# Routing of a mixture-of-experts layer in two halves of 16 images, with a table region per expert and pieces fetched by row

## The chip, the cores and the metric

One core of a Trainium2 chip runs the whole program. The metric is the device time of one execution in microseconds; the lower the better. The kernel before takes 896.27 us, the median of three runs.

## The reference, cut to what matters

32 images of 96 x 96 pixels become 36 patch tokens each, to which a class token and 77 text tokens are joined: 32 x 114 = 3648 tokens of 192 channels. One attention layer follows, inside each image, and then a feed-forward layer with a shared expert (each token) and 8 routed experts (each token goes to its best two).

```python
h = concat([tokens(x), txt], axis=1)                  # (32, 114, 192)
h = h + attn(layernorm(h))
flat = layernorm(h).reshape(-1, 192)
scores = sqrt(softplus(flat @ gate_w))                # (3648, 8)
_, indices = top_k(scores + gate_bias, 2)
weights = take(scores, indices); weights /= clip(weights.sum(-1), 1e-6)
combine = zeros((3648, 8)).at[arange, indices].add(weights)
y = expert(flat, w1s, w2s, w3s)                       # 192 -> 768 -> 192
out_e = expert_e(flat, w1[e], w2[e], w3[e])           # 8 experts
h = h + y + einsum('etd,te->td', out_e, combine)
```

## The kernel before, in words

The program is written by hand for five engines, with semaphores; the order of the work on each engine is the order in which its code stands. It has three stages.

**Embedding**: patches are transposed and multiplied, the tokens are stored into `h`.

**Attention**: a loop over groups `g` of 4 images (`G = 4`, `NG = 8`), software-pipelined. In turn `g` VectorE normalises group `g + 1`, takes statistics of `g + 2`, normalises for the feed-forward layer group `g - 2` (`normalise`, L1175, after GpSimd's `rstd`, L528), prepares the next expert's weights (`scales`, `unit_lo`, L1154 and L1159), and adds the context of group `g - 1` (L1295), whose statistics follow (`group_stats`). SP stores the normalised rows of group `g - 2` into `xrows` and `h` into `acc` in HBM (`store_rows`). TensorE makes the gate logits of group `g - 3` (L966, L967), ACT writes them into `logits` (L744). TensorE's loop has one turn more than VectorE's, in which the last gate logits are made.

**Feed-forward**: positions `c` of 256 rows each (`BW`, two sub-blocks `SUB` of 128). The positions 0 to 12 (`PA = 13`) are blocks of tokens through the shared expert, 13 to 48 (`PR = 36`) are blocks of routed tokens, each through one expert, and the last two are again shared. A position is a `step(c)` of three thirds (`ND = 3`) on TensorE: `up_third` (L1045 to L1049), `down_third` of the position before (L1065 to L1067), and after the second up-third `row_transposes(c + 1)` (L1026). Each third gives 128 x 512 hidden values: ACT applies silu (L801), VectorE clamps and multiplies (L1486, L1490), ACT makes the fp16 high part `hhi` (L810), and the low part `hlo` is made for the first `HEAD = 4` positions by GpSimd (`low_third`, L564 and L565) and later by VectorE (L1502). A clamp of third n waits until the low part of third n - 2 is made, and a down-third waits for its own. ACT evacuates a position's output (`y_evac`, L790) into `ysb`, whose two buffers come free when the accumulation of the position two before has landed (`y_done`). GpSimd issues that accumulation into `acc`: `add_shared` (L572) for shared positions, `add_routed` (two indirect DMAs, L588) for routed ones.

**Routing** lies between. After the last logits VectorE computes, with instructions each of which waits for the one before (`link`), the softplus (exp on ACT, L776), the root by Newton steps, the best two experts, the weights, the ranks of each token within its expert (two products on TensorE with a triangular matrix and with ones, L1081 and L1082), the cumulated counts over the 32 images (`tiles_before`), the blocks per expert, and each token's slot in a table. In the trace the softplus stands ahead of the first expert product; the rest is laid between the thirds of positions 0 to 3. All of it works on 32 images x 8 experts = 256 columns. Then GpSimd, after its last `low_third`, scatters (token number, weight) of each image and rank into `slot_table` in HBM: 64 indirect DMAs of 114 rows (L620), after each eighth one `add_shared`. It waits for all of them and reads the table back (L627) into `ids`; with it the rows of the first routed blocks are gathered from `xrows` (`gather_rows`, copy L596 and two indirect DMAs L602) and VectorE scales `yscale`.

```python
for t in range(NS):
    for k in range(TOPK):
        pool.indirect_dma_start(out=slot_table, ...).then_inc(ids_out, 16)
    if t % 4 == 3 and c < PA - 2:
        add_shared(c)
        c += 1
pool.wait_ge(ids_out, 16 * NS * TOPK)
pool.dma_start(ids..., slot_table...).then_inc(ids_in, 16)
```

## Time and profile before

| what | value |
|---|---|
| median of 3 runs | 896.27 us (lowest 896.17) |
| profiled execution | 897.43 us |
| its span, first to last instruction | 895.4 us |
| TensorE busy, share of the span | 712.0 us, 80% |
| VectorE busy | 545.0 us, 61% |
| ACT busy | 413.7 us, 46% |
| GpSimd busy | 431.6 us, 48% |
| mean granted TensorE clock | 0.892 |

All durations come from the one profiled execution, whose own time is 897.43 us. Times within it are microseconds from the start of its span. PE is TensorE, DVE VectorE, POOL GpSimd. "idle before <- releaser" is the idle time of the engine ahead of an instruction and what ended it. Memory names are those of the program; most small buffers share one tile called `arena`.

### The profile page before, as it was taken

What the parts mean: (1) busy time and instruction counts of PE and PEld (TensorE: products, weight loads), DVE (VectorE), ACT (ScalarE), POOL (GpSimd) and SP (SyncE); (2) the same over time, 40 slices, a digit from 0 to 9 for tenths busy, and PEclk for the clock granted to TensorE, in tenths of its full rate; (3) what the DMA queues carried; (4) which work ended last, traced back from release to release, by engine and by line L of the source; (5) the groups of instructions that cost most, each with busy time, mean ns of one, the idle gap of its engine ahead of it and who ended that gap; (6) DMA issues with size and microseconds to landing.
All of it is one profiled execution on the core that took longest, in us unless ns stands there. A gap on an engine that the chain in (4) does not pass through costs nothing. (4 is left out here: it accounts for less than half of the span.)

```text
span 895.4 us, 18708 instructions
## 1 busy us (share of the span) xinstructions
PE 712.0 (80%) x6102; PEld 629.3 (70%) x6103; DVE 545.0 (61%) x1056; ACT 413.7 (46%) x713; POOL 431.6 (48%) x424
## 2 busy tenths in 40 slices
PE   3884557777674887997709999999999999999992
PEld 2773345566563676886608989888888888888892
DVE  2236565555555899974506776666667666666672
ACT  2242566665751333453304555444545555455551
POOL 3014344443320355888863555555555555555541
PEclk9886677777865999999959999999999999999997
DMA  9813234444442012222122222222222222222325
GB/s 226 202 32 97 77 95 119 114 131 134 142 127 72 25 31 33 43 34 30 11 36 52 31 42 41 41 46 42 46 42 41 42 44 41 41 41 42 59 32 148
DMA packets 52108, 61.00 MB, mean 68 GB/s; under 512 B 7867, under 2 KB 44423, under 8 KB 52007
## 3 DMA queue, kind: packets, MB, share of 16 engines
q1 hardware_dynamic: 31991, 40.59, 16.1%
q0 software_dynamic: 20080, 19.92, 14.6%
q8 instruction: 23, 0.38, 0.2%
q14 instruction: 14, 0.11, 0.0%
HBM read 42.49 MB, written 19.84 MB: 70 GB/s over the span
## 5 line engine op out<-in xcount | busy, mean ns | idle before, releaser
L588 POOL DMA_INDIRECT acc<-arena x72 | 125.4, 1741 | 134.3 <-DMA acc<-arena 99.8
L1502 DVE SCALAR_TENSOR_TENSOR arena<-arena,bscale 128x512 f16<-128x512 f32 x141 | 106.0, 752 | 137.6 <-ACT arena L810 137.3
L1045 PE MATMUL banks<-arena,W 128*128 128x256 f16 x612 | 168.9, 276 | 21.4 <-DVE arena L1474 10.6
L810 ACT ACTIVATE arena<-arena,bscale 128x512 f16<-128x512 f32 x153 | 110.3, 721 | 157.5 <-DVE arena L1490 157.5
L1046 PE MATMUL banks<-arena,W 128*128 128x256 f16 x612 | 168.5, 275 | 0.0
L1047 PE MATMUL banks<-arena,W 128*128 128x256 f16 x612 | 168.3, 275 | 0.0
L1048 PE MATMUL banks<-arena,W 128*128 128x256 f16 x612 | 168.2, 275 | 0.0
L1049 PE MATMUL banks<-arena,W 128*128 128x256 f16 x612 | 168.1, 275 | 0.0
L1065 PE MATMUL banks<-W,arena 128*128 (+1 forms) x612 | 151.7, 248 | 13.1 <-ACT arena L790 9.6
L1067 PE MATMUL banks<-W,arena 128*128 (+1 forms) x612 | 151.6, 248 | 0.0
L1066 PE MATMUL banks<-W,arena 128*128 (+1 forms) x612 | 151.5, 248 | 0.0
L801 ACT ACTIVATE arena<-banks,bscale 128x512 f32<-128x512 f32 x153 | 104.6, 684 | 97.6 <-PE banks L1049 97.6
L1486 DVE TENSOR_SCALAR arena<-banks,bscale 128x512 f32<-128x512 f32 x153 | 123.3, 806 | 10.7 <-PE banks L1049 10.3
L1490 DVE SCALAR_TENSOR_TENSOR arena<-arena 128x512 f32<-128x512 f32 x153 | 107.7, 704 | 17.6 <-ACT arena L801 0.7
L602 POOL DMA_INDIRECT arena<-xrows,arena x72 | 76.3, 1060 | 40.6 <-POOL arena L596 29.6
L620 POOL DMA_INDIRECT slot_table<-pairs,arena x64 | 79.3, 1239 | 19.5 <-issue 19.5
L1045 PEld LDWEIGHTS banks<-arena,W 128*128 (+1 forms) x612 | 60.5, 99 | 32.4 <-DVE arena L1490 9.8
L1065 PEld LDWEIGHTS banks<-W,arena 128*128 128x128 f16 x612 | 60.2, 98 | 18.4 <-ACT arena L790 7.1
L1047 PEld LDWEIGHTS banks<-arena,W 128*128 (+1 forms) x612 | 60.5, 99 | 7.6
L1048 PEld LDWEIGHTS banks<-arena,W 128*128 (+1 forms) x612 | 60.4, 99 | 7.7
L1049 PEld LDWEIGHTS banks<-arena,W 128*128 (+1 forms) x612 | 60.4, 99 | 7.3
L1046 PEld LDWEIGHTS banks<-arena,W 128*128 (+1 forms) x612 | 60.6, 99 | 5.7
(224 smaller groups left out, 1226.7 us busy)
## 6 DMA issues: line engine op xcount, KB each, us to landing
arena<-in_L_ffn_w SPq DMA_DIRECT2D x16, 384.0 KB, 3.2
arena<-in_L_ffn_w SPq DMA_DIRECT2D x32, 192.0 KB, 4.0
arena<-in_L_ffn_w SPq DMA_DIRECT2D x8, 576.0 KB, 5.4
arena<-xrows SPq DMA_DIRECT2D x14, 256.0 KB, 2.7
W<-in_x SPq DMA_DIRECT2D x6, 576.0 KB, 9.4
acc<-arena POOLq DMA_DIRECT2D x15, 192.0 KB, 4.2
out<-acc SPq DMA_DIRECT2D x1, 2496.0 KB, 10.0
xrows<-arena SPq DMA_DIRECT2D x8, 308.0 KB
```

The lines of the kernel that those rows point to most:

```text
L588: pool.indirect_dma_start(out=acc, out_offset=IO(sidx[:, SUB * q + u:SUB * q + u + 1], 0), in_=ysb[:, q, u, :], in_offset=None, compute_op ...
L810: act.activation(hhi[:, r, :], act_h[:, n_of(c, r) % 2, :], ACT.Copy, scale=bscale[:, 3, ds(c + 2 * i, 1)]).then_inc(hhi_ready, 1)
L1045: pe.matmul(dst, hi, xT[:, q, 0, :], start=True, stop=False)
L1046: pe.matmul(dst, hi, xT[:, q, 1, :], start=False, stop=False)
L1047: pe.matmul(dst, lo, xT[:, q, 0, :], start=False, stop=False)
L1048: pe.matmul(dst, tails, xT[:, q, 2, :], start=False, stop=False)
L1049: mm = pe.matmul(dst, tails, xT[:, q, 3, :], start=False, stop=True)
L1065: pe.matmul(dst, hhi[:, r, cols], hi, start=first, stop=False)
L1066: pe.matmul(dst, hlo[:, r, cols], hi, start=False, stop=False)
L1067: mm = pe.matmul(dst, hhi[:, r, cols], lo, start=False, stop=last)
L1486: dve.tensor_scalar(act_h[:, q, :], banks[:, 2 + q, 0:HW_], bscale[:, 1, p], bscale[:, 2, p], ALU.min, ALU.max).then_inc(clamp_ready, 1)
L1490: dve.scalar_tensor_tensor(act_h[:, q, :], act_s[:, q, :], SILU_LIMIT, act_h[:, q, :], ALU.min, ALU.mult).then_inc(hid_ready, 1)
```

## The change

The routing is done twice, each time for 16 images (`HT = 16`, 128 columns), with shared scratch buffers that move in the arena.

First half (images 0 to 15, whose logits are there after group 6's turn begins): on VectorE the magnitudes stand at the end of turn `g = 6`, softplus and root at the end of `g = 7`, the best two, mask and weights at the end of `g = 8`, ranks, cumulated counts and slots at `g = 9`. TensorE makes the rank products of the first half behind its whole attention loop (`rank(vc_bank("r"))`). ACT's exp stands in turn 7.

Second half: where the whole routing stood, on 128 columns; the rank products stand in position 1 in place of 2.

So that the first half's slots are known before the second half's counts, each expert has a region of its own of `ROWS_E = 30` table rows of 128 slots; the table grows from 9216 to 32768 entries, is filled by two DMAs in place of one, and a slot is the place in the table itself. VectorE works out which 72 of the 256 rows are used (`table_rows`), and GpSimd fetches these pieces of 128 entries by an indirect DMA, one row to a partition (`idrows`). TensorE transposes them in position `ID_STEP = 11` behind the row transposes, VectorE copies the indices out of the bank (`ids_ready`) and scales `yscale` there.

On GpSimd the scatters of images 0 to 3 stand ahead of the first `low_third`, those of images 4 to 15 one image behind each `low_third`, and those of 16 to 31 after the head, with one `add_shared` after two images. The last `add_shared` calls stand behind the first gathers.

```diff
@@ gpsimd
+            def scatter(t):
+                for k in range(TOPK):
+                    pool.indirect_dma_start(out=slot_table, out_offset=IO(pidx.bitcast(U32)[0:T, k, t:t + 1], 0),
+                                            in_=pairs[0:T, t, k, :], in_offset=None).then_inc(ids_out, 16)
+            pool.wait_ge(idz_out, 16 * TABLE_FILLS)
+            pool.wait_ge(slots_ready, 1)
+            for t in range(4):
+                scatter(t)
             pool.wait_ge(btab_shared, 1)
             for c in range(HEAD):
                 for r in range(ND):
                     low_third(c, r)
+                    scatter(4 + ND * c + r)
                 if c >= 1:
                     add_shared(c - 1)
-            pool.wait_ge(slots_ready, 1)
-            pool.wait_ge(idz_out, 16)
+            assert 4 + ND * HEAD == HT
+            pool.wait_ge(slots_ready, 2)
             c = HEAD - 1
-            for t in range(NS):
-                for k in range(TOPK):
-                    pool.indirect_dma_start(out=slot_table, out_offset=IO(pidx.bitcast(U32)[0:T, k, t:t + 1], 0),
-                                            in_=pairs.bitcast(I32)[0:T, t, k, :], in_offset=None).then_inc(ids_out, 16)
-                if t % 4 == 3 and c < PA - 2:
+            for t in range(HT, NS):
+                scatter(t)
+                if t % 2 and c < PA - 3:
                     add_shared(c)
                     c += 1
-            assert c == PA - 2, c
+            assert c == PA - 3, c
+            pool.wait_ge(idx_ready, 1)
             pool.wait_ge(ids_out, 16 * NS * TOPK)
-            pool.dma_start(ids.bitcast(I32), slot_table.rearrange("(p b) a -> p b a", p=128)).then_inc(ids_in, 16)
-            pool.wait_ge(ids_in, 16)
+            pool.indirect_dma_start(out=idrows[0:NSUB, :], out_offset=None,
+                                    in_=slot_table.rearrange("(r c) a -> r (c a)", c=128),
+                                    in_offset=IO(rowidx.bitcast(U32)[0:NSUB, 0:1], 0)).then_inc(ids_in, 16)
+            pool.wait_ge(ids_ready, 1)
@@ tensor
+            def rank(bank):
+                pe.matmul(banks[0:T, bank, 0:HR], before[0:T, 0:T], mask16[0:T, :], start=True, stop=True)
+                pe.matmul(banks[:, bank, HR:2 * HR], ones16[0:T, :], mask16[0:T, :], start=True, stop=True
+                          ).then_inc(rank_done, 1)
+            pe.wait_ge(mask_ready, 1)
+            rank(vc_bank("r"))
...
                 if c == RANK_STEP:
-                    pe.wait_ge(mask_ready, 1)
-                    pe.matmul(banks[0:T, RANK_BANK, 0:NR], before[0:T, 0:T], mask16[0:T, :], start=True, stop=True)
-                    pe.matmul(banks[:, RANK_BANK, NR:2 * NR], ones16[0:T, :], mask16[0:T, :], start=True, stop=True
-                              ).then_inc(rank_done, 1)
+                    pe.wait_ge(mask_ready, 2)
+                    rank(RANK_BANK)
+                if c == ID_STEP and type(i) is int:
+                    pe.wait_ge(ids_in, 16)
+                    for k in range(2):
+                        mm = pe.transpose(banks[:, ID_BANK, k * NSUB:(k + 1) * NSUB],
+                                          idrows[0:NSUB, k:256:2], identf[0:NSUB, 0:NSUB])
+                    mm.then_inc(ids_full, 1)
@@ scalar
+                if g == 7:
+                    act.wait_ge(e_abs, 1)
+                    act.activation(rt[1][0:T, :], rt[0][0:T, :], ACT.Exp).then_inc(e_exp, 1)
@@ vector, in the loop over g
+                if g == 6:
+                    dve.wait_ge(tr_free, TRNO["gate", 3] + 1)
+                    magnitudes(0)
+                if g == 7:
+                    dve.wait_ge(e_exp, 1)
+                    softplus_ratio()
+                    softplus_square()
+                    softplus_series(6, 1)
+                    softplus_sum(0)
+                    root_guess()
+                    for _ in range(3):
+                        root_step()
+                if g == 8:
+                    dve.wait_ge(gate_in, 48)
+                    root_end()
+                    best_at(0)
+                    best_one(0, first)
+                    best_score(0, 0, first)
+                    best_at(0)
+                    best_one(0, second)
+                    mask()
+                    best_score(0, 1, second)
+                    weights(0)
+                if g == 9:
+                    dve.wait_ge(w_lo, NE + 1)
+                    ranks(0)
+                    tiles_before(1, 8)
+                    half_end(0)
+                    slots_of_experts(region)
+                    slots_of_tokens(0, first)
+                    slots_of_tokens(1, second)
+                    table_places(0)
@@ vector, table rows and the position loop
+            def table_rows():
+                link(dve.tensor_scalar(blk.bitcast(I32)[:, 1, 0:1], pcol.bitcast(I32)[:, 0:1], SUB.bit_length() - 1, None,
+                                       ALU.logical_shift_right))
+                dve.tensor_copy(blk[:, 0, 0:1], blk.bitcast(I32)[:, 1, 0:1])
+                dve.tensor_copy(blk[:, 0, 1:2], pcol.bitcast(I32)[:, 0:1])
+                dve.memset(jump[:, 0:1], 0.0)
+                link(dve.tensor_scalar(jump[:, 1:NE], nblk[:, 0:NE - 1], -float(SUB), float(ROWS_E), ALU.mult, ALU.add))
+                link(dve.tensor_scalar(chosen, start, blk[:, 0, 0:1], None, ALU.is_le))
+                link(dve.tensor_tensor(chosen, chosen, jump, ALU.mult))
+                link(dve.tensor_reduce(blk[:, 0, 2:3], chosen, axis=AX.X, op=ALU.add))
+                link(dve.tensor_tensor(blk[:, 0, 2:3], blk[:, 0, 2:3], blk[:, 0, 1:2], ALU.add))
+                dve.tensor_copy(rowidx.bitcast(U32)[:, 0:1], blk[:, 0, 2:3]).then_inc(idx_ready, 1)
...
+            for c in range(HEAD + (NE + 1) // ND, PA):
+                for r in range(ND):
+                    third(c, r)
+                    if (c, r) == (ID_STEP, 1):
+                        dve.wait_ge(ids_full, 1)
+                        dve.tensor_copy(ids[:, :], banks[:, ID_BANK, 0:NSUB]).then_inc(ids_ready, 1)
+                        dve.tensor_tensor(yscale[:, PA:PA + PR, :], bscale[:, 4, PA:PA + PR].unsqueeze(2)
+                                          .to_broadcast([128, PR, SUB]),
+                                          banks[:, ID_BANK, NSUB:2 * NSUB].rearrange("p (b s) -> p b s", s=SUB), ALU.mult
+                                          ).then_inc(yscale_ready, 1)
@@ sync
-            sp.wait_ge(const_ready, 12)
-            sp.dma_start(slot_table.rearrange("(p b) a -> p (b a)", p=128), empty[:, :]).then_inc(idz_out, 16)
+            sp.wait_ge(const_ready, 13)
+            fill = TABLE_ROWS // TABLE_FILLS
+            for k in range(TABLE_FILLS):
+                sp.dma_start(slot_table.rearrange("(p b) a -> p b a", p=128)[:, k * fill:(k + 1) * fill, :],
+                             empty.rearrange("p (b a) -> p b a", a=2)).then_inc(idz_out, 16)
```

Of VectorE, around the last normalisation for the feed-forward layer (L1175 before, L1220 now). Before, the statistics of the last group stand directly ahead of it, and behind it the copy of the tail channels, then the scale tables:

```order
L1295 SCALAR_TENSOR_TENSOR h<-banks,arena,h 114x192 x4
L1166 BN_STATS arena<-h 114x6 x4
L1170 BN_AGGR arena<-arena 114x2 x4
L1175 TENSOR_SCALAR arena<-h,arena 114x192 x4
L1262 COPY arena<-arena 114x4x64
L1305 TENSOR_SCALAR d<-winv 128x9
L1306 TENSOR_SCALAR d<-wscale 128x9
```

Now the last rows of the 23 that stand between the statistics and it, and the first of the 27 behind it (L1386 reads the rank product):

```order
L1373 TENSOR_TENSOR arena<-arena 114x128
L1367 TENSOR_TENSOR logits<-arena 114x128
L1368 TENSOR_REDUCE arena<-logits 114x16
L1376 TENSOR_TENSOR arena<-arena 114x16
L1377 TENSOR_SCALAR arena<-arena 114x16
L1378 RECIPROCAL arena<-arena 114x16
L1380 TENSOR_TENSOR pairs<-arena 114x16 x2
L1220 TENSOR_SCALAR arena<-h,arena 114x192 x4
L1494 COPY arena<-arena 114x4x64
L1386 COPY arena<-banks 114x128
L1387 COPY arena<-banks 128x128
L1397 COPY arena<-arena 128x8
```

The normalisation has moved behind the 23, the scale tables behind the 27. Of GpSimd, the end of the four head positions, before (L564, L565 the low part, L572 an accumulation, L620 a scatter):

```order
L564 TENSOR_SCALAR arena<-arena,bscale 128x512
L565 TENSOR_TENSOR arena<-arena 128x512
L572 DMA acc<-arena 128x2x192
L620 DMA slot_table<-pairs,arena 9216x2 x8
L572 DMA acc<-arena 128x2x192
```

And now (L581, L582 the low part, L589 an accumulation, L627 a scatter):

```order
L627 DMA slot_table<-pairs,arena 32768x2 x2
L581 TENSOR_SCALAR arena<-arena,bscale 128x512
L582 TENSOR_TENSOR arena<-arena 128x512
L627 DMA slot_table<-pairs,arena 32768x2 x2
L589 DMA acc<-arena 128x2x192
L627 DMA slot_table<-pairs,arena 32768x2 x4
L589 DMA acc<-arena 128x2x192
```

Two scatters have moved behind each low part of the head, and four, no longer eight, stand between two accumulations behind it. Of TensorE, behind the last gate products (L998, L999), now:

```order
L998 MATMUL banks<-arena,xsT 114x8
L999 MATMUL banks<-arena,xsT 114x8
L1049 MATMUL banks<-arena,before 114x128
L1050 MATMUL banks<-arena,ones 128x128
L1067 MATMUL banks<-identf,arena 128x128 x4
```

The two rank products of the first half (L1049, L1050) stand behind every gate product and ahead of the first row transposes (L1067).

## Rows read from the trace of the kernel before

**Rows 1.** The page, busy tenths of TensorE in 40 slices of 22.4 us.

```profile
PE   3884557777674887997709999999999999999992
```

**Rows 2.** TensorE's waits, 289.5 to 469.2 us: total, times, longest.

```profile
PE banks L1026 <- DMA arena<-xrows,arena: 22.7, 1, 22.7
...
PE banks L1065 <- ACT arena L790: 9.6, 3, 4.1
```

**Rows 3.** GpSimd in order of time: start, duration, instruction, [idle before <- releaser].

```profile
460.93 0.62 POOL L627 DMA_DIRECT2D arena<-slot_table  x1 [0.22 <-issue]
463.93 0.18 POOL L596 COPY arena<-arena 128x2 uint32<-128x2 uint32 x1 [2.38 <-DMA arena<-slot_table]
```

**Rows 4.** TensorE in order of time, the row transposes of six steps.

```profile
393.06 0.60 PE L1026 MATMUL banks<-identf,arena 128*128 128x128 f32 x4
...
403.01 0.60 PE L1026 MATMUL banks<-identf,arena 128*128 128x128 f32 x4
...
418.87 0.60 PE L1026 MATMUL banks<-identf,arena 128*128 128x128 f32 x4
...
430.72 0.60 PE L1026 MATMUL banks<-identf,arena 128*128 128x128 f32 x4
...
469.15 1.11 PE L1026 MATMUL banks<-identf,arena 128*128 128x128 f32 x4 [22.73 <-DMA arena<-xrows,arena]
...
481.63 0.60 PE L1026 MATMUL banks<-identf,arena 128*128 128x128 f32 x4
```

**Rows 5.** VectorE's waits, 258 to 272.1 us.

```profile
DVE arena L1175 <- POOL arena L528: 2.9, 2, 1.5
DVE h L1295 <- PE banks L1010: 1.3, 2, 0.9
DVE W L1154 <- ACT W L664: 0.6, 1, 0.6
```

**Rows 6.** VectorE in order of time, a narrow and a wider instruction.

```profile
322.53 0.18 DVE L1386 TENSOR_TENSOR arena<-arena 114x32 f32<-114x32 f32 x1
...
331.45 0.35 DVE L1407 TENSOR_TENSOR arena<-arena 128x192 f32<-128x192 f32 x1
```

**Rows 7.** All engines in order of time, the end of attention.

```profile
279.98 0.20 ACT L744 ACTIVATE logits<-banks 114x32 f32<-114x32 f32 x1 [4.00 <-PE banks L967]
...
281.78 1.75 DVE L1334 RECIPROCAL arena<-arena 114x256 f32<-114x256 f32 x1
...
288.81 0.69 DVE L1474 TENSOR_TENSOR arena<-banks,arena 128x512 f16<-128x512 f32 x1
...
289.56 0.39 PE L1045 MATMUL banks<-arena,W 128*128 128x256 f16 x1 [7.51 <-DVE arena L1474]
```

**Rows 8.** Groups by line, GpSimd, 296 to 460 us; last, all of L620.

```profile
L565 POOL TENSOR_TENSOR arena<-arena 128x512 f16<-128x512 f32 x12 | 14.7, 1225 | 1.0
L564 POOL TENSOR_SCALAR arena<-arena,bscale 128x512 f32<-128x512 f32 x12 | 9.4, 787 | 50.1 <-ACT arena L810 50.0
...
L620 POOL DMA_INDIRECT slot_table<-pairs,arena x64 | 79.3, 1239 | 19.5 <-issue 19.5
L572 POOL DMA_DIRECT2D acc<-arena x8 | 11.1, 1383 | 0.0
...
L620 POOL DMA_INDIRECT slot_table<-pairs,arena x64: 1100/1215/1605, 351.1 to 458.2; - x64
```

**Rows 9.** GpSimd in order of time, first and last low part of the head.

```profile
296.61 0.98 POOL L564 TENSOR_SCALAR arena<-arena,bscale 128x512 f32<-128x512 f32 x1 [24.66 <-ACT arena L810]
...
348.23 1.47 POOL L565 TENSOR_TENSOR arena<-arena 128x512 f16<-128x512 f32 x1
```

**Rows 10.** GpSimd in order of time, an accumulation issue.

```profile
484.51 1.34 POOL L572 DMA_DIRECT2D acc<-arena  x1 [5.58 <-ACT arena L790]
```

**Rows 11.** DMA issues: count and median us from issue to landing.

```profile
arena<-xrows,arena POOLq DMA_INDIRECT x72, 2.8
```

**Rows 12.** Busy time in one stretch: PE, PEld, DVE, ACT, POOL, clock, DMA.

```profile
302.00:313.00 11.00, 8.17 (x75) 6.48 (x72) 10.34 (x18) 3.70 (x7) 4.30 (x5) 1.00 0.08 25
```

More of the change, by code:

```diff
@@ new lines, in softplus_series, with softplus_sum @@
+            def softplus_series(high, low):
+                for k in range(high, low - 1, -1):
+                    link(dve.scalar_tensor_tensor(rt[3][R, :], rt[3][R, :], 1.0 / (2 * k + 1), rt[2][R, :],
+                                                  ALU.add, ALU.mult))
+            def softplus_sum(w):
+                link(dve.scalar_tensor_tensor(rt[3][R, :], rt[3][R, :], 1.0, rt[1][R, :], ALU.add, ALU.mult))
+                link(dve.tensor_scalar(rt[0][R, :], half(logits, w)[R, :], 0.0, None, ALU.max))
+                link(dve.scalar_tensor_tensor(rt[0][R, :], rt[3][R, :], 2.0, rt[0][R, :], ALU.mult, ALU.add))
@@ new lines, in mask, with weights @@
+            def mask():
+                dve.tensor_tensor(mask16[R, :], rt[2][R, :], rt[3][R, :], ALU.add).then_inc(mask_ready, 1)
+            def weights(w):
+                link(dve.tensor_tensor(best[R, 4, :], best[R, 2, :], best[R, 3, :], ALU.add))
+                link(dve.tensor_scalar(best[R, 4, :], best[R, 4, :], 1e-6, None, ALU.max))
+                link(dve.reciprocal(best[R, 4, :], best[R, 4, :]))
+                for k in range(2):
+                    ins = dve.tensor_tensor(pairs[R, HT * w:HT * (w + 1), k, 1], best[R, 2 + k, :], best[R, 4, :], ALU.mult)
+                link(ins)
@@ new lines, in _, with half_end @@
+            total, nblk, end, start = small[:, 0, :], small[:, 1, :], small[:, 2, :], small[:, 3, :]
+            region, jump, chosen, base = small[:, 6, :], small[:, 7, :], small[:, 8, :], small[:, 9, :]
+            def half_end(w):
+                a, b = sums
+                last = a[:, (HT - 1) * NE:]
+                if w:
+                    dve.tensor_tensor(total, last, base, ALU.add)
+                    link(dve.tensor_tensor(b, a, rt[0], ALU.subtract))
+                    link(dve.tensor_tensor(base, base, region, ALU.add))
+                else:
+                    dve.tensor_copy(base, last)
+                    for e in range(NE):
+                        dve.memset(region[:, e:e + 1], float(128 * ROWS_E * e))
+                    link(dve.tensor_tensor(b, a, rt[0], ALU.subtract))
@@ L1507, in step @@
                     third(c, r, i)
-            dve.wait_ge(e_exp, 1)
-            dve.wait_ge(gate_in, 48)
+            magnitudes(1)
+            dve.wait_ge(e_exp, 2)
             softplus_ratio()
```

356 lines of the change are left out of this document (172 added, 184 removed).

## The prediction

> **What bounds the kernel now.** I read the busy slices first, then TensorE's waits, then the order of time around the longest of them, then the pace of the steps. In the slices [rows 1] the reader is to see one hole: after a stretch at nine tenths TensorE falls to 0 in slice 21 (448 to 470 us) and then works at nine tenths to the end. Its waits [rows 2] name the hole: 22.7 us once at L1026, the transposes of a block's rows, for rows gathered from xrows. In GpSimd's own order of time [rows 3] the cause shows: the read of the slot table is issued at 460.93, the copy of its first indices follows at 463.93, only then the gathers. Everything before that read is GpSimd's list of 64 scatters.
>
> The step pace says the same from the other side [rows 4]. The transposes of block c+1 stand in the middle of step c, so two of these rows bound one step. From 393.06 to 403.01 a step takes 9.95 us, a bare TensorE step. The next two take 15.86 and 11.85: output evacuations wait for the accumulation of two blocks before (9.6 us of waits in [rows 2]), which stands behind eight scatters on GpSimd. Then comes one of 38.43 with the hole, and one of 12.48, the first after it, partly at a low clock. The change attacks exactly this chain; it pays with VectorE work in the attention tail and with GpSimd work in the first four steps.
>
> **Term 1, routing of half the images inside attention.** 25 instructions are put at the end of group 7, 23 at the end of group 8, 27 at group 9, each linked to the one before. They stand on VectorE ahead of the normalisation L1175, which feeds the rest of the chain. What cover is there? VectorE's waits from 258 to 272 us [rows 5]: 2.9 us in two before L1175, the longer 1.5, and between these 0.6 before a weight's low part and 1.3 in two before the context sums. Price of one: a 192-wide tensor_tensor took 0.35 us, a 32-wide one 0.18 [rows 6]; on that line 128 columns are 0.28, and with an estimated 0.035 of link 0.315 (from 283.53, the reciprocal's end, to 288.81 [rows 7] 12 linked instructions of 256 columns take 5.28, 0.44 each). Those with one input I put at 0.265, the 128-wide reciprocal at half of 1.75 [rows 7] plus its fixed part, 0.98. Group 7: 19 x 0.315 + 5 x 0.265 + 0.98 = 8.3. Less 1.5, the first normalisation comes 6.8 later. The 1.9 us of the other waits absorb a part, but ACT's weight pass and the probability evacuation are late with it, so I take off only 1.4: 5.4. Group 8: 18 x 0.315 + 5 narrow ones of together 1.0 = 6.7, less the other 1.4: the last normalisation is 10.7 late.
>
> Group 9's 27 need the rank product. That is issued on TensorE behind the last gate product, and VectorE stands still until then, though it had idle time there. Before, the logits are evacuated at 279.98 and VectorE begins right after [rows 7]. Now: rank product done 280.45 + 10.7; 5.7 us for the 27 (15 linked wide ones at 0.315, 4 unlinked copies at 0.1, 8 memsets at 0.07), 1.2 for the scale tables that no longer lie in the idle time, 0.55 magnitudes, 0.45 exp, and a softplus of half the width, 4.9 in place of 7.4. xt_low stands at 293.2 + 10.7 = 303.9 against 288.81. The first expert product (289.56 before) moves by **+15.1**. Bounds: with 32-wide prices throughout the shift is 10, with 256-wide ones 22.
>
> **Term 2, the first four steps.** Here GpSimd splits off the low part of the hidden activations, 12 times, and TensorE's down products need each. Before, it has time: 12 times (0.79 + 1.23) [rows 8], and the first starts 7.05 us after TensorE's start, the last ends at 349.70 [rows 9], 60.1 after it (4.6 us a third). Now two scatters stand behind each. A scatter costs 1.24 with 0.305 of issue before it [rows 8]. One third of a step becomes 0.79 + 0.08 + 1.23 + 2 x 1.545 + 0.06 = 5.24 us on GpSimd, where TensorE needs 9.95 / 3 = 3.32 and VectorE, with its routing half as wide, under 4. GpSimd sets the pace: 7.05 + 2.1 + 11 x 5.24 + two accumulation issues of 1.38 = 69.6 us to the same point: **+9.4**. Bounds from the shortest and longest scatters (1.10 and 1.605, [rows 8]; the mean lies between): 4.8 and 6.0 a third, +4.5 to +18. The eight scatters of the first four images start at the slots' end, 12.4 us, and end before the first low part is wanted: no cost. Their cover is TensorE's 7 us of first products and the softplus.
>
> **Term 3, steps 4 to 11.** 32 scatters are left, four between two accumulations: 6.2 + 1.4 = 7.6 us of GpSimd per step of 9.95. The outputs no longer wait for it: (15.86 - 9.95) + (11.85 - 9.95) = **-7.8**. VectorE's block scales stay where they were.
>
> **Term 4, fetch and hole.** The accumulation of block 9 is issued when its output is evacuated, 2.88 us after the transposes of that step, by the pair 481.63 and 484.51 [rows 4, 10]. Then 1.34 for its issue, four scatters; the last starts at +9.2 and lands 2.8 later, priced as a gather [rows 11]; the fetch of 72 pieces of 1 KB is an indirect DMA too, another 0.3 + 2.8: +15.1. TensorE asks for it behind the transposes of the next step, at 9.95 + 0.6 = 10.6. So a new wait of 4.5 us stands in step 11, where none was, with the down products of block 10 behind it. Such a wait lowers the clock: the step of 15.86 holds a wait of 4.1 and is still 1.8 too long; I add that 1.8. Two transposes of 72 rows add 0.5. The gathers of blocks 13 and 14 are then issued a whole step before they are wanted; the 22.7 go, and nothing is late next. 9.95 + 4.5 + 1.8 + 0.5 = 16.8 in place of 38.43: **-21.6**. The step after returns to 9.95: **-2.5**. Bounds of the new wait: 0 (were the landings free) to 8.
>
> The Trainium skill, "DMA: Bandwidth & Descriptors", section on the anatomy of one DMA on the SWDGE path, gives about 2.0 us fixed plus bytes over 436 GB/s; 72 KB would be 2.2. The gathers' row shows 2.8 for 128 KB. By the page the new wait would be 3.3 and the sum 1.2 better; the row decides.
>
> At nothing: the second table fill (SP issues 0.6 us more while tokens are still computed), the larger memset and one iota at the program's start, ACT's extra exp (it waits for weights there). Table positions are now linear, which drops three small instructions.
>
> **Sum.** 15.1 + 9.4 - 7.8 - 21.6 - 2.5 = -7.4 us. Against the profiled execution of 897.43 (its span of 895.4 and 2.0 around it) that is 890.0; it ran 1.2 above the median of 896.27, so I forecast **888.9**.
>
> **Rivals.**
> *The clock falls in the first steps (slower).* With GpSimd as pace, TensorE pauses in every third, busy 3.32 of 5.24. If the granted clock goes to 1.2 GHz there, a third takes 6.64, 1.40 more than GpSimd's, up to 12 times: 888.9 + 16.8 = 905.7. It turns the sign from 5.3 low thirds on. For it: the busy share would be lower than anything in today's steps. Against: 302 to 313 us, busy 8.17 of 11, stands at clock 1.00 [rows 12]. The Trainium skill, "TensorE: Matmul & The Clock Gate", section on the second failure mode, says that frequent micro-idles between groups of matmuls make the clock oscillate; by that rule, 905.7; the row so far speaks against it.
> *The tail of attention hides the routing (faster).* VectorE is idle for 4.8 us in [rows 5], and TensorE, ACT and DMA also wait there. Were the two blocks in groups 7 and 8 covered, term 1 would be 4.4 and the time 878. Against: the normalisation is on the chain that ends the stage, and in-order VectorE stands ahead of it.
> *GpSimd does not set the pace (faster).* If scatters in the first steps are cheaper than in [rows 8] and VectorE's halved routing decides, a third is about 3.9 in place of today's 4.6, term 2 becomes -8 and the time 871.5. Against: the 64 scatters ran back to back with 0.3 between.
> *The hole only moves (change does less than it says).* If the last landing or the indirect fetch takes 5 us longer than a gather, all of it is TensorE's wait: 894.
>
> **How the numbers follow.** Forecast 0.55, low clock 0.12, hidden routing 0.14, pace not GpSimd's 0.10, moved hole 0.09. The range 874 to 906 takes in the low clock and hidden routing and leaves out the 871.5. A measurement of this kernel tells about 2% from no change (878.3, 914.2). Faster by over 2%: all of the third, 0.4 of the second, a rest of the forecast: 0.19. Slower: the tail of the low clock with the upper bound of term 1: 0.05. Within: 0.76.
>
> **What would show it.** First expert product at about 304.6; GpSimd with little idle time from there to some 374, 5.2 us a third, and TensorE's waits there naming the low part that L565 makes before; steps 9 and 10 at 10 us; a wait of about 4.5 for the fetched pieces in step 11; no wait at the transposes of block 13. I am wrong if the first expert product starts before 300, if a head step takes under 14 us, or if clock rows of 0.5 stand in the head.

## The result and the profile after

The changed kernel takes 887.47 us, the median of four runs (885.53 to 887.79), against 896.22 for the kernel before: a ratio of 0.9899, 95% interval 0.9879 to 0.9918. One run of the kernel before, of 931.93 us, fell in a slower state and is left out of the ratio. Forecast were 888.9 us and "within 2%". Its profiled execution took 887.79 us with a span of 886.0, so the two profiled executions differ by 9.6 us. The terms had summed to 7.4.

The busy slices of TensorE in the page after, beside [rows 1]:

```profile
PE   3884557777655467799979999999999999999992
```

The reader is to see that slices 19 to 21 now read 9 9 7, where they read 7 7 0, and that slices 12 to 17 read 5 5 4 6 7 7, where they read 7 4 8 8 7 9: the hole is gone, and TensorE is idler at the end of attention and in the first positions. TensorE's waits from 289 to 480 us, to be read against [rows 2]:

```profile
PE banks L1086 <- DVE arena L1581: 14.9, 5, 11.3
PE banks L1106 <- POOL arena L582: 9.1, 5, 2.8
PE banks L1126 <- DMA arena<-slot_table,arena: 4.8, 1, 4.8
...
PE banks L1049 <- DVE arena L1373: 2.7, 1, 2.7
```

The 22.7 us for gathered rows and the 9.6 for evacuations are gone. The waits of a down-third (L1106) for GpSimd's low part (L582) are 9.1 us in five, where 1.9 in four stood before; new are one of 4.8 for the fetched pieces and 2.7 for the second half's mask (L1373). The 11.3 at L1086 is the wait ahead of the first expert product, 7.51 in [rows 7].

**The ends of the stages.** VectorE in order of time, the last two normalisations for the feed-forward layer (L1220) with what stands around them, and the first expert product:

```profile
257.02 0.38 DVE L1215 BATCH_NORM_AGGREGATE arena<-arena 114x2 f32<-114x6 f32 x4
257.32 0.20 DVE L1320 TENSOR_SCALAR arena<-arena 114x128 f32<-114x128 f32 x1
257.55 0.95 DVE L1321 RECIPROCAL arena<-arena 114x128 f32<-114x128 f32 x1
...
265.81 1.25 DVE L1220 TENSOR_SCALAR arena<-h,arena 114x192 f32<-114x192 f32 x4
...
274.73 0.26 DVE L1350 TENSOR_TENSOR arena<-arena 114x128 f32<-114x128 f32 x1
...
281.44 1.25 DVE L1220 TENSOR_SCALAR arena<-h,arena 114x192 f32<-114x192 f32 x4
...
289.90 0.29 DVE L1386 COPY arena<-banks 114x128 f32<-114x128 f32 x1 [6.88 <-PE banks L1050]
...
302.65 0.39 PE L1086 MATMUL banks<-arena,W 128*128 128x256 f16 x1 [11.30 <-DVE arena L1581]
```

Group 7's block runs from 257.32 to 265.81, 8.5 us; group 8's from 274.73 to 281.44, 6.7; then VectorE stands still for 6.88 until the rank product. The first expert product is 13.1 later than before. The attention stage itself came 1.15 earlier in this execution (the aggregation of the third-last group's statistics starts at 237.63, before at 238.78); net of that the routing costs 14.2. Taking that drift off is sound here: from this aggregation to the first expert product it is 64.8 to 65.1 us in the changed kernel and in five below whose code between the two is the same, and 50.8 in the kernel before.

**The step pace.** Row transposes (L1067), where [rows 4] have L1026:

```profile
338.10 0.60 PE L1067 MATMUL banks<-identf,arena 128*128 128x128 f32 x4
...
353.04 0.60 PE L1067 MATMUL banks<-identf,arena 128*128 128x128 f32 x4
...
368.86 0.60 PE L1067 MATMUL banks<-identf,arena 128*128 128x128 f32 x4
...
442.99 0.60 PE L1067 MATMUL banks<-identf,arena 128*128 128x128 f32 x4
...
461.11 0.60 PE L1067 MATMUL banks<-identf,arena 128*128 128x128 f32 x4
```

From block 3 to 4 it takes 14.94 and from 4 to 5 15.82 (the row of block 12 at 442.99 ends three steps of 9.96); from block 12 to 13 18.12, where 38.43 stood. Below I call *head* the stretch from the first expert product to the transposes of block 5: 66.2 us here, 59.2 before; and *fetch step* the one from the transposes of block 12 to those of block 13.

**Who sets the pace of the head.** Busy time in two stretches of it: PE, PEld, DVE, ACT, POOL, clock, DMA share, GB/s:

```profile
309.00:345.00 36.00, 24.58 (x234) 21.08 (x231) 32.60 (x73) 12.96 (x23) 28.21 (x27) 1.00 0.15 27
345.00:372.00 27.00, 20.72 (x186) 17.89 (x187) 16.65 (x38) 9.04 (x16) 23.46 (x23) 0.94 0.26 26
```

To 345 us VectorE is busy for 32.6 of 36 and GpSimd for 28.2; then VectorE falls to 16.7 of 27 and GpSimd stays at 23.5, nearly full if its issue gaps are added. So the pace changes hands at about 345 us. TensorE's waits say the same, from 303 to 338 us and then from 338 to 369:

```profile
PE banks L1086 <- DVE arena L1581: 13.7, 2, 11.3
PE banks L1049 <- DVE arena L1373: 2.7, 1, 2.7
PE banks L1086 <- DVE arena L1597: 2.5, 2, 1.3
PE banks L1086 <- DVE arena L1387: 0.9, 1, 0.9
```

```profile
PE banks L1106 <- POOL arena L582: 8.1, 4, 2.8
```

In the first stretch every wait is for VectorE (the 11.3 us ended with the first product), in the second all are for the low part. GpSimd by groups over 309 to 372 us, where [rows 8] had the same work:

```profile
L627 POOL DMA_INDIRECT slot_table<-pairs,arena x24 | 27.8, 1158 | 5.9 <-issue 5.9
L582 POOL TENSOR_TENSOR arena<-arena 128x512 f16<-128x512 f32 x12 | 13.8, 1154 | 1.0
L581 POOL TENSOR_SCALAR arena<-arena,bscale 128x512 f32<-128x512 f32 x12 | 9.7, 807 | 6.3 <-ACT arena L842 6.0
```

The 6.0 us of idle time ahead of L581 are GpSimd waiting for the high part, that is for what VectorE and ACT give it. And VectorE has a burden of its own, which shows when the two engines are laid side by side, GpSimd first:

```profile
310.46 1.16 POOL L582 TENSOR_TENSOR arena<-arena 128x512 f16<-128x512 f32 x1
...
316.85 1.15 POOL L582 TENSOR_TENSOR arena<-arena 128x512 f16<-128x512 f32 x1
```

```profile
310.55 1.22 DVE L1345 TENSOR_TENSOR arena<-arena 114x128 f32<-114x128 f32 x1
...
312.48 0.29 DVE L1345 TENSOR_TENSOR arena<-arena 114x128 f32<-114x128 f32 x1
...
316.94 1.21 DVE L1358 TENSOR_TENSOR logits<-logits,rankof 114x128 f32<-114x128 f32 x1
```

The instruction of L1345 takes 0.29 us alone and 1.22 where it starts just after GpSimd's subtraction; it ends 0.15 behind it. This burden is not new. The kernel before has it with 256 columns, 0.42 us alone, GpSimd first:

```profile
301.47 1.20 POOL L565 TENSOR_TENSOR arena<-arena 128x512 f16<-128x512 f32 x1
```

```profile
301.69 1.26 DVE L1358 TENSOR_TENSOR arena<-arena 114x256 f32<-114x256 f32 x1
```

What is new is how closely the routing is laid. The second half's routing does not stand where the whole one stood: its rank products come a position earlier, and what was spread over eleven gaps between VectorE's clamps, from the root to the table places, stands in seven. In the first five gaps VectorE has 44 routing instructions with 17.5 us of busy time (307.1 to 334.3 us), where the kernel before has 26, twice as wide, with 13.8 (294.1 to 317.6).

**The fetch step.** GpSimd in order of time, against [rows 3], and TensorE at its wait:

```profile
442.44 1.22 POOL L627 DMA_INDIRECT slot_table<-pairs,arena  x1 [0.30 <-issue]
445.83 1.00 POOL L653 DMA_INDIRECT arena<-slot_table,arena  x1 [2.17 <-DMA slot_table<-pairs,arena]
453.49 0.18 POOL L613 COPY arena<-arena 128x2 uint32<-128x2 uint32 x1 [6.66 <-DVE arena L1670]
```

```profile
448.42 0.52 PE L1126 MATMUL banks<-identf,arena 72*128 72x72 f32 x2 [4.82 <-DMA arena<-slot_table,arena]
```

Last scatter, its landing, fetch, landing, transposes: the pieces are there 15.4 us after the transposes of block 11 (433.0), forecast was 15.1. The granted clock is 0.5 from 447.8 to 454.6 us.

### The profile page after: what moved, and what is told of

Same layout as the page of the kernel before. It is cut to its first block and busy times, and to the rows that moved or that the text cites. A ratio compares the mean times of both kernels' runs of the same rounds, so it can differ in the third digit from the quotient of the medians.

```text
span 886.0 us, 18776 instructions
## 1 busy us (share of the span) xinstructions
PE 712.1 (80%) x6106; PEld 630.5 (71%) x6107; DVE 558.0 (63%) x1140; ACT 413.5 (47%) x714; POOL 430.1 (49%) x425
## 3 DMA queue, kind: packets, MB, share of 16 engines
q0 software_dynamic: 20096, 19.92, 15.4%
## 5 line engine op out<-in xcount | busy, mean ns | idle before, releaser
L1086 PE MATMUL banks<-arena,W 128*128 128x256 f16 x612 | 168.7, 276 | 21.7 <-DVE arena L1581 14.9
L1106 PE MATMUL banks<-W,arena 128*128 (+1 forms) x612 | 151.6, 248 | 10.8 <-POOL arena L582 9.1
L1597 DVE SCALAR_TENSOR_TENSOR arena<-arena 128x512 f32<-128x512 f32 x153 | 107.0, 699 | 17.3 <-DVE arena L1593 0.5
L627 POOL DMA_INDIRECT slot_table<-pairs,arena x64 | 77.9, 1216 | 40.5 <-issue 40.2
L1086 PEld LDWEIGHTS banks<-arena,W 128*128 (+1 forms) x612 | 60.4, 99 | 31.6 <-DVE arena L1581 14.3
L1106 PEld LDWEIGHTS banks<-W,arena 128*128 128x128 f16 x612 | 60.2, 98 | 14.9 <-POOL arena L582 11.0
```

Source lines behind the costliest of these rows:

```text
L1086: pe.matmul(dst, hi, xT[:, q, 0, :], start=True, stop=False)
L1106: pe.matmul(dst, hhi[:, r, cols], hi, start=first, stop=False)
L1597: dve.scalar_tensor_tensor(act_h[:, q, :], act_s[:, q, :], SILU_LIMIT, act_h[:, q, :], ALU.min, ALU.mult).then_inc(hid_ready, 1)
```

## Experiments

After the result my theory was: (1) VectorE's two blocks are on the path in full, since they stand ahead of the normalisation; (2) the head is paced by VectorE in its first seven thirds and by GpSimd, low part plus two scatters, in the last five; (3) the fetch step's wait is the chain of last scatter, landing and fetch, and each microsecond that it starts earlier is one won. The rivals stand in the expectations. All nine kernels derive from the changed one. Columns: median and 95% interval of the ratio to the kernel before, then first expert product, head, and fetch step of the profiled execution. The ratios are to the kernel before as it ran beside each group, with medians of 896.15 to 897.97; differences to the changed kernel are between medians taken at different times, so one of 2 us says little by itself.

| kernel | us | ratio | first product | head | fetch step |
|---|---|---|---|---|---|
| before | 896.22 | | 289.56 | 59.2 | 38.43 |
| changed | 887.47 | 0.9879 to 0.9918 | 302.65 | 66.2 | 18.12 |
| fetch earlier | 880.20 | 0.9766 to 0.9848 | 302.23 | 66.2 | 10.74 |
| blocks hidden | 879.57 | 0.9751 to 0.9832 | 297.46 | 65.8 | 17.63 |
| no head scatters | 899.06 | 1.0002 to 1.0042 | 303.49 | 56.5 | 28.24 |
| nine more | 889.49 | 0.9875 to 0.9931 | 307.50 | 66.2 | 16.53 |
| hidden, fetch | 872.82 | 0.9714 to 0.9768 | 296.15 | 65.4 | 10.46 |
| nine head images | 876.48 | 0.9756 to 0.9804 | 301.48 | 61.8 | 12.21 |
| rank later | 885.59 | 0.9865 to 0.9903 | 303.48 | 65.9 | 16.95 |
| all three | 867.43 | 0.9657 to 0.9710 | 294.11 | 61.0 | 12.07 |
| one input | 881.39 | 0.9767 to 0.9866 | 303.56 | 60.6 | 16.58 |

### Fetch earlier

```diff
-                if t % 2 and c < PA - 3:
+                if t in (17, 20, 23, 25, 27, 29):
                     add_shared(c)
...
                                     in_offset=IO(rowidx.bitcast(U32)[0:NSUB, 0:1], 0)).then_inc(ids_in, 16)
+            add_shared(PA - 4)
```

> The changed kernel with the scatters of images 16 to 31 spread over six gaps between accumulations in place of seven, and the fetch of the table pieces issued ahead of the accumulation of block 9. Theory (the wait in step 11, 4.8 us, and the 6.8 us at the low clock behind it come from the four scatters that stand behind that accumulation): the fetch lands before TensorE asks, the wait goes, the step of 18.1 falls to 10.5 and the next from 10.6 to 10.0, 8.2 us less: 879.3 against 887.5. Rival (the fetch or its row indices are late for another reason, such as the landing of an indirect read): the wait stays at 3 us or more and the time falls by under 3.

880.20 us, 7.3 below the changed kernel. GpSimd in order of time:

```profile
435.31 1.22 POOL L627 DMA_INDIRECT slot_table<-pairs,arena  x1 [0.30 <-issue]
440.35 0.99 POOL L653 DMA_INDIRECT arena<-slot_table,arena  x1 [3.82 <-DMA slot_table<-pairs,arena]
441.35 1.40 POOL L589 DMA_DIRECT2D acc<-arena  x1
```

The last scatter goes out 7.1 us earlier, the fetch 5.5 (it waits 3.8 for the last landing in place of 2.2, as the last scatter takes 4.2 us to land, where the last two of the changed kernel take 2.5 and 2.6; why, I have not settled), and the wait for the pieces is no longer among TensorE's waits; the fetch step is 10.74. The clock stands at 0.5 nowhere between 348.4 and 860 us. So the wait cost its 4.8 us and what followed from it, and no evacuation took its place. The step behind stays at 10.81, where 10.0 was expected.

### Blocks hidden

```diff
+                if g == 7:
+                    dve.wait_ge(e_exp, 1)
+                    softplus_ratio()
+                    softplus_square()
+                    softplus_series(6, 1)
...
                     link(dve.reciprocal(rinv[0:T, :], rowsum[0:T, r:r + G]))
+                    if g == 7:
+                        softplus_sum(0)
+                        root_guess()
+                    if g == 8:
+                        root_step()
```

The first part stands behind the row maxima (`max_ready`) of turn 7, the second ahead of the context sums: 19 of the 48 instructions. The other 29, that is two root steps and the whole block of turn 8 (root's end, best two, mask, weights), go to turn 9, behind the last normalisation and ahead of the rank copies.

> The changed kernel with the same 48 routing instructions of groups 7 and 8 put where VectorE stands idle: the softplus behind the row maxima of group 7 and ahead of its context sums, one Newton step ahead of the context sums of group 8, the rest behind the last normalisation, where VectorE stood idle for 6.9 us. Theory (these instructions stand on the chain that ends attention): the last normalisation comes 10 us earlier, some 2 us are given back at the rank product, first expert product at 294 to 295 in place of 302.65, the whole 8 to 9 us less: 879. Rival (the end of attention is set by ACT, DMA or TensorE, so that it hides them wherever they stand): first expert product at 302, no change in the whole.

879.57 us, 7.9 below. VectorE in order of time shows what was and what was not hidden:

```profile
274.53 1.25 DVE L1220 TENSOR_SCALAR arena<-h,arena 114x192 f32<-114x192 f32 x4 [1.42 <-POOL arena L545]
...
282.84 0.29 DVE L1373 TENSOR_TENSOR arena<-arena 114x128 f16<-114x128 f32 x1
...
284.71 0.29 DVE L1386 COPY arena<-banks 114x128 f32<-114x128 f32 x1
```

The last normalisation stands at 274.53 in place of 281.44 and waits for GpSimd again, as in [rows 5]. The rank copy no longer waits for TensorE at all: now VectorE's own list is the chain. The 29 instructions in front of it run from 276.02 to 284.71, 8.7 us, in the place of a wait of 6.88. First product 297.46, 5.2 earlier, where 294 to 295 were expected; against the mark inside attention (239.29 here, 237.63 in the changed kernel) it is 6.9. Against the same mark the last normalisation is 8.6 earlier than in the changed kernel and still 2.0 later than before, so the 19 inside attention are not wholly hidden either. This kernel's profiled execution took 883.11 us, 3.5 more than its median, so the rows do not account for the whole 7.9.

### No head scatters

```diff
                     low_third(c, r)
-                    scatter(4 + ND * c + r)
...
-            for t in range(HT, NS):
+            for t in range(4, NS):
                 scatter(t)
-                if t % 2 and c < PA - 3:
+                if t % 4 == 3 and c < PA - 3:
```

> The changed kernel with none of the 24 scatters in the first four steps; those of images 4 to 31 follow behind them, eight between two accumulations as before the change. Theory (GpSimd's scatters pace the thirds of positions 1 to 3): TensorE's waits for the low part, 9.1 us in five, go, and the five row-transposes intervals from 290.3 to 368.9 shrink by about 9; the steps behind grow to 13.6 each as in the kernel before, the fetch comes some 25 us later: the whole 12 to 18 us slower, 900 to 905. Rival (VectorE's routing or the mask wait paces the head): the head keeps its length within 2 us.

899.06 us, 11.6 above the changed kernel, just short of the 12 to 18 expected. TensorE's waits from 289 to 480 us:

```profile
PE banks L1123 <- DMA arena<-slot_table,arena: 16.0, 1, 16.0
...
PE banks L1103 <- ACT arena L819: 9.3, 2, 9.1
...
PE banks L1103 <- POOL arena L582: 0.8, 1, 0.8
```

The head shrinks by 9.8 us to 56.5, but its first three intervals are 19.13, 13.06 and 15.28, where the changed kernel has 19.27, 13.15 and 15.41; the gain lies in the two behind (11.22 and 9.96). So without any scatter the first seven thirds keep their pace, which takes GpSimd's scatters out as their cause. Behind the head the steps do not grow to 13.6 each, as I had expected: one takes 21.85, the others at most 11. Later 24 scatters more stand ahead of the fetch, and TensorE waits again for an evacuation, 9.1 us, and longer for the pieces, 16.0.

### Nine more instructions

```diff
-                    for _ in range(3):
+                    for _ in range(6):
                         root_step()
```

> The changed kernel with three more Newton steps (nine linked instructions of 128 columns, 2.9 us, which leave the root as it is) in the block at the end of group 7. Theory (that block is on the path): 2.5 to 3.0 us slower, 890.2. Rival (attention's tail covers it): under 0.5 us.

889.49 us. The first product is 4.85 later, of which 1.68 stand already at the mark inside attention (239.31): 3.2 are left for nine instructions of 0.327, 2.9. The price is that of the instructions alone: no cover is left there. The median rose by 2.0, and its interval (0.9875 to 0.9931) takes in the changed kernel's, so the times do not tell the theory from the rival; the rows do. Of the 4.85 the profiled fetch step, 16.53 with one low stretch of the clock half as long, gives 1.6 back.

### Hidden further, with the fetch earlier

The edit of the first experiment, and of the second with two root steps in turn 7, the third and the root's end in turn 8, and the rest behind the last normalisation.

> The changed kernel with the early fetch of run e1 and with the routing of the first half laid into VectorE's idle times as in run e2, with one Newton step more ahead of the context sums of group 7, one in the wait for rstd after it, and the end of the root in the same wait of group 8. Theory (both gains are independent and VectorE's chain sets the end of attention): first expert product at about 295 (302.65 in the changed kernel, 297.5 in e2), no wait for the pieces in step 11, the whole 14 to 15 us less than the changed kernel: 873. Rival (an earlier start of the feed-forward stage makes GpSimd's list of scatters late again): a wait of 3 us or more for the pieces, 877 or above.

872.82 us, 14.7 below the changed kernel, where the two parts alone gave 7.3 and 7.9: they add up within what these medians can tell.

### Nine images in the head

```diff
-                    scatter(4 + ND * c + r)
+                    if ND * c + r in (0, 1, 2, 3, 4, 5, 6, 8, 10):
+                        scatter(4 + (0, 1, 2, 3, 4, 5, 6, 8, 10).index(ND * c + r))
...
-            for t in range(HT, NS):
+            for t in range(13, NS):
                 scatter(t)
-                if t % 2 and c < PA - 3:
+                if t in (15, 18, 21, 24, 27, 29):
```

The accumulation behind the fetch is as in the first experiment.

> The changed kernel with the early fetch of e1, and only nine of the twelve images scattered in the head, behind thirds 0 to 6, 8 and 10; the other three follow behind the head, three images between two accumulations. Theory (GpSimd paces thirds 7 to 11 alone; before them VectorE does): TensorE's waits for the low part, 9.1 us in five, fall to 3 to 4, the fetch is still in time: 5 us less than e1, 875. Rival (GpSimd's list as a whole is the bound, so a scatter taken from the head comes back as a wait for the pieces): 879 to 881, with a wait for the pieces in step 11.

876.48 us. Three images fewer in the thirds that GpSimd paces, and the head falls by 4.4 to 61.8, the waits for the low part from 9.1 to 4.4. A wait of 1.6 for the pieces comes back, at no low clock, and the fetch step is 1.5 longer than with the early fetch alone, so the time is 3.7 below that kernel and not the 5 expected; a part of the rival is in it. The scatters taken out stood behind the thirds 7, 9 and 11. The last pair stood behind every low part and could hold none up; the other four, at 1.16 and 0.25 of issue, are 5.6 us of GpSimd, of which 4.4 came back.

### Rank products of the second half later

```diff
-                if c == RANK_STEP:
-                    pe.wait_ge(mask_ready, 2)
-                    rank(RANK_BANK)
...
                 up_third(c, i, 2, up)
+                if c == RANK_STEP:
+                    pe.wait_ge(mask_ready, 2)
+                    rank(RANK_BANK)
                 down_third(c, i, 0, up)
...
             third(1, 1)
+            third(1, 2)
             ranks(1)
             tiles_before(1, 8)
-            third(1, 2)
```

TensorE's wait for those copies moves into the next position.

> The changed kernel with the rank products of the second half issued one up-third later in position 1 (and VectorE's copies of them one third later), so that TensorE does not stand still for the mask (2.7 us in the changed kernel). Theory (VectorE, busy without a gap from third 0 to third 6, sets the pace there, and TensorE's wait only shows it): the wait goes and comes back ahead of up products, under 1 us in the whole. Rival (the wait is a stop of its own that was missed in the prediction): 2.5 us less, 885.

The mask wait of 2.7 us is gone, and the head is 65.9 in place of 66.2: the waits for the low part rise from 9.1 to 10.8 and those for L1581 by 1.1. The wait removed was no cause; the next one took its place. The median, 1.9 below and nearer to the rival's 885, does not come from there: of the 2.6 us between the two profiled executions the head gives 0.3, the fetch step (16.95, with a shorter low stretch of the clock) 1.2, and 1.5 lie behind it, which I do not explain. The theory held in the trace; the median alone could not have told.

### One input in place of two

```diff
-                pool.tensor_tensor(hlo[:, r, :], act_h[:, n % 2, :], hhi[:, r, :], ALU.subtract).then_inc(hlo_ready, 1)
+                pool.tensor_scalar(hlo[:, r, :], act_h[:, n % 2, :], 0.0, 0.0, ALU.mult, ALU.add).then_inc(hlo_ready, 1)
```

> In the head the second GpSimd instruction of each low part (two inputs, 1.15 us) becomes one with one input that writes zeros: the low part is left out of the first four positions, everything else is as in the changed kernel. Beside it one VectorE instruction of 0.29 us takes 1.21 in each third. Theory (the two engines hinder each other only in two-input instructions, and VectorE sets the pace of thirds 0 to 6): no narrow VectorE instruction of over 1 us is left beside it, VectorE gets back some 0.9 us in each of the thirds 0 to 6, GpSimd 0.35 in the later ones: the first five steps (78.6 us) fall by 6 to 8 and the time to about 880 to 882. Rival 1 (VectorE is stretched by any work on GpSimd, or by the two engines' traffic): the long ones stay, and only GpSimd's 0.35 x 12 is left at most: 0 to 4 us, 884 to 887. Rival 2 (the low part sets no pace): 887, unchanged.

881.39 us; the head falls by 5.6 to 60.6. That is between the theory's 6 to 8 and the first rival's 0 to 4. GpSimd and then VectorE in order of time:

```profile
310.59 0.70 POOL L581 TENSOR_SCALAR arena<-arena,bscale 128x512 f32<-128x512 f32 x1 [2.58 <-ACT arena L842]
311.38 0.62 POOL L582 TENSOR_SCALAR arena<-arena 128x512 f16<-128x512 f32 x1
```

```profile
310.74 0.68 DVE L1347 SCALAR_TENSOR_TENSOR arena<-arena 114x128 f32<-114x128 f32 x1
311.46 0.68 DVE L1345 TENSOR_TENSOR arena<-arena 114x128 f32<-114x128 f32 x1
312.17 0.34 DVE L1346 SCALAR_TENSOR_TENSOR arena<-arena 114x128 f32<-114x128 f32 x1
```

No VectorE instruction over 0.95 us is left from 302 to 372 us, but my condition was wrong: an instruction beside a one-input instruction of GpSimd is stretched too, 0.68 against 0.29, and the two end 0.13 and 0.14 us behind GpSimd's. What decides is how long GpSimd's tensor instruction lasts, not how many inputs it has. The new one lasts 0.62 in place of 1.15, 6.5 us less in twelve, and the head gave back 5.6. The steps tell where: between the transposes of block 1 and block 3 it is 2.4 us, though the kernel without scatters won nothing there and TensorE waits for VectorE alone, so these are VectorE's; the other 3.2 lie behind, where TensorE waits for the low part (5.3 us from 338 to 369 in place of 8.1).

### All three

The edits of *hidden further* and of *nine images* together.

> The changed kernel with all three: routing in VectorE's idle times as in e5, early fetch, nine images in the head as in e6. Theory (the three places are independent): 873 less 5, 868. Rival (GpSimd's list is then the bound): 872 or above, with a wait for the pieces of some 5 us.

867.43 us, ratio 0.9684 (0.9657 to 0.9710): faster than both kernels, 20 us below the changed one. The pace of the head (61.0), the hidden blocks (first product 294.11) and the fetch step (12.07) are those of the parts.

## Why the prediction was right in the sum, and where not

**Term 1, +15.1: measured +13.1, or +14.2 net of an attention stage that ran 1.15 us ahead.** The mechanism held in this placement: blocks of 8.5 and 6.7 us against 8.3 and 6.7, VectorE idle until the rank product, the last normalisation 10.6 late against 10.7. Behind it the 27 instructions took 4.6 us in place of 5.7 and the softplus 5.3 in place of 4.9. The nine instructions more cost 3.2 for 2.9, which bears out that no cover is left. That the tail of attention hides the routing was wrong for this placement and right in part for another: with 19 of the instructions behind the row maxima and ahead of the context sums, and 29 in VectorE's idle time ahead of the rank copies, 6.9 us are won back.

**Term 2, +9.4: measured +7.0, and its reason held for five thirds of twelve.** The step that failed is "VectorE, with its routing half as wide, under 4". From 309 to 345 us VectorE was busy for 32.6 of 36, to 338 us TensorE waited for it alone, and a third took 4.4 us in one step (13.15) and 5.1 in the next (15.41). Two sizes were missed. Half the width takes 0.29 us where the 256-wide form took 0.42 in the trace before. The rows for this stood ahead of the forecast in [rows 6] (0.18 for 32 columns: most of the price is fixed), and I had used them for term 1 but not here. And the code lays this routing closer, 44 instructions in the first five gaps for 26, which I had not counted: the work in them rose from 13.8 to 17.5 us, though each instruction became cheaper. No kernel here lays them apart, so this part is read from the rows and not tested. The instructions held beside GpSimd's low part add to the load in both kernels, so they were in the 4.6 us a third of today and are no reason for the rise. Without scatters the first three intervals stay as they are and the last two fall by 9.6. In the last five thirds GpSimd does set the pace, at 4.9 us and not 5.24: from 348.65 to 353.55 one period, with scatters of 1.13 and 1.26 in place of 1.24 and 0.19 of issue ahead of the first. That the two engines' paces lay so near each other, and the sum so near its size, was luck. The eight scatters ahead cost nothing, as said.

**Term 3, -7.8: measured -7.8.** Steps 9 and 10 take 9.96, and no evacuation is waited for.

**Term 4, -21.6 and -2.5: measured -20.3 and -1.9.** The wait is 4.82 against 4.5, and it vanishes where the last scatter goes out 7 us earlier. The mis-sized part is the clock: 1.8 was priced from a step with one low stretch of 3.4 us. The fetch step of the changed kernel leaves 18.12 - 9.96 - 4.82 - 0.5 = 2.8 for it, with the clock at 0.5 for 6.8 us. In the kernels with 16.53, 16.95 and 16.58 the low stretch is 3.4 us long, and the same sum leaves 1.2 to 1.6. Why it is now the one, now the other, is open. The Trainium skill, "DMA: Bandwidth & Descriptors", section on the anatomy of one DMA, would have made the landing 2.2; the trace has 2.5 for the fetch and 2.5 and 2.6 for the last two scatters ahead of it, between the page's figure and the 2.8 used; over all 64 scatters the median is 3.6.

**The rivals.** Two signs that I had named against me were there: a head step under 14 us (13.15, the second), and a low clock in the head. It is 0.5 from the first product to 307.8 us, as it was before to 295.3, and again for 3.4 us from 345.4. In the kernel with hidden blocks there are four between 311.6 and 359.4, and its head is not longer (65.8). TensorE waits for others there, and the time of its slower matmuls seems to come out of those waits: those for the low part are 7.7 us in place of 9.1, those for VectorE's product (L1597, there L1600) 0.8 in place of 2.7. The Trainium skill, "TensorE: Matmul & The Clock Gate", section on the second failure mode, says that frequent micro-idles between groups of matmuls make the clock go up and down. The trace agrees, with these four stretches, but the head shows no cost of it. GpSimd does not set the pace: true up to 345 us, but at 4.4 to 5.1 us a third and not 3.9, so nothing was won by it. The hole only moves: no, the landings were near their price. And a reading: in [rows 1] two slices at seven tenths stand between the stretch at nine tenths and the 0 of slice 21; there the evacuation waits are.

So the total came within 1.5 us of the forecast through misses of -0.9, -2.4, +1.3 and +0.6 in the terms and 1.15 of attention's own drift; the working was not as exact as the total.

## To carry to other kernels

When an instruction is made half as wide, price it again from rows: here 128 columns cost 0.29 where 256 cost 0.42, so splitting a chain of small instructions in two makes its sum longer. Then count how many of them the new code lays between two pieces of the engine's other work. Work that is moved ahead of a producer on the path is free only in a spot where the same engine waits today; ask for each block which wait it fills, and put the last link of a chain of DMAs (here one accumulation fewer ahead of the fetch) in front of what may come later. Removing a wait of 2.7 us gave 0.3 here, as the engine behind it set the pace.

## What was not expected of the hardware

- A VectorE instruction that starts beside a tensor instruction of GpSimd often ends only with it or up to 0.15 us behind it: 0.29 becomes 1.22 beside one of 1.16, and 0.68 beside one of 0.62 or 0.70. In the kernel before 0.42 becomes 1.26, and ends 0.28 behind. Two-input instructions, copies and some narrow one-input ones show it, reductions over the same 128 columns stay at 0.29. Beside scatters most stay at 0.29 too; four in the changed kernel from 347 to 372 us (0.56 to 0.81 us) end within 0.03 us of the end of a scatter's issue, so these are not wholly free of it.
- A wait of 4.8 us on TensorE was followed by a low clock of 3.4 us in some kernels and of 6.8 in others, with fetch steps of 16.5 to 17.0 and 17.6 to 18.1.
- The end of the attention stage moved by up to 2.8 us between kernels whose code up to there is the same or nearly so (aggregation at 236.54 to 239.31), as much as some effects looked for here: a mark inside the unchanged stage has to be subtracted first.
